# Two transformer layers on one core: layer 2's router on four column quarters and with two maxima, first expert's weights split during its attention, other orders in layer 1's attention

### Which function is being tuned?

```python
def attention(x):                       # x: (b, c, l) = (8, 256, 512)
    q = transpose(x, (2, 0, 1))         # for each of 512 columns an (8, 256) matrix
    scores = einsum('lnc,lmc->lnm', q, q) / sqrt(256)
    msg = einsum('lnm,lmc->lnc', softmax(scores), q)
    return x + transpose(msg, (1, 2, 0))

def ffn(x):                             # 8 experts, 2 for each row
    probs = softmax(x @ gate_w.T)
    top_vals, top_idx = top_k(probs, 2)
    top_vals = top_vals / sum(top_vals)
    h = silu(x @ w1[e].T) * (x @ w3[e].T)       # (rows, 800)
    return weighted sum over both experts of h @ w2[e].T
```

### What does the change do?

In layer 1's attention TensorE issues the value matmuls and the transposes of the second keys before the chunk's matmuls, VectorE takes the reciprocal before the maxima, and ScalarE copies the turned queries between the second and the third of its exponentials. The table of rows by expert is blanked at the start of layer 1's attention and not in layer 2. In layer 2 the router's four partial products go to four column quarters of TensorE and are added up by the matmul that turns them; the two chosen experts come from two maxima in place of ranks; the inverse root comes from GpSimd's power; VectorE shares the copies by entry. The first expert's weights come through two buffers and are split in across_batch, on ScalarE, GpSimd and VectorE, and the last two low parts at the start of the experts.

```diff
--- before.py
+++ after.py
+    put("fold4", p[:, None] % 32 == e[None, :])
+    put("prefer", np.tile(E - e, (P, 1)))
     return c
...
         with ExitStack() as scope:
-            room2 = sb(scope, "room2", [P, 2 * SLOT])
-            s.raw0 = sb(scope, "first_expert", [P, SLOT])
-            s.result = sb(scope, "attention_out", [P, 2 * NT * 2 * 64])
-            s.C, s.C_from = sb(scope, "consts2_sb", [P, NCONST - LAYER2_AT]), LAYER2_AT
-            s.room(room2)
+
+            sb(scope, "first_expert_place", [P, 2 * SLOT])
+            s.raw0 = sb(scope, "first_raw", [P, 2, CHUNK])
+            s.room(sb(scope, "room2", [P, 2 * SLOT + 4 * KT_PER_D * P + 2 * (FT + 1) * P - 2 * CHUNK]))
             across_batch(s)
-        with ExitStack() as scope:
-            s.W = sb(scope, "expert_weights", [P, 4 * SLOT], F32R)
-            s.xgT = sb(scope, "rows_t", [P, 2, 2, KT_PER_D * P], F32R)
-            s.actT = sb(scope, "act_t", [P, 2, (FT + 1) * P], F32R)
-            s.room(s.X[:, :, :].rearrange("p t n -> p (t n)"))
+        s.room(s.X[:, :, :].rearrange("p t n -> p (t n)"))
         s.kept = sb(ctx, "kept", [P, 2, NT, D])
...
@@ -799,25 +808,36 @@
             pe.wait_ge(roped, chunks_before(b, m, n, live))
             w.project(bb, qt)
-        if live:
-            w.score(b, m, n)
-            if chunk_here(b, m, live):
-                if m in (5, 13) and not (first and m == 5):
-                    pe.wait_ge(proj_used, b * 2 if m == 5 else b * 2 + 1)
-                w.chunk(b, m, n)
-        three = behind(3)
-        if three and (live or m < 3) and three[1] % 4 == 3:
-            w.values(three[0], three[1] // 4, n - 3)
         two = behind(2)
-        if two and (live or m < 2):
-            if kw(two[1]) == SEQ:
-
+        two = two if two and (live or m < 2) else None
+
+        def turn_second_keys():
+            if two and kw(two[1]) == SEQ:
                 if last_entry(b) and (b > LAST or m > 10):
                     pe.wait_ge(k1_out, two[0] * 8 + two[1] - 8)
                 else:
                     pe.wait_ge(q_out, min(n + PRO - 1, 16 * NB) if last_entry(b) else n + PRO - 1)
                 w.turn_p(two[1], n - 2, 1)
+
+        three = behind(3)
+
+        def values_here():
+            if three and (live or m < 3) and three[1] % 4 == 3:
+                w.values(three[0], three[1] // 4, n - 3)
+
+        if live:
+            w.score(b, m, n)
+            values_here()
+            turn_second_keys()
+            if chunk_here(b, m, live):
+                if m in (5, 13) and not (first and m == 5):
+                    pe.wait_ge(proj_used, b * 2 if m == 5 else b * 2 + 1)
+                w.chunk(b, m, n)
+        if not live:
+            values_here()
+            turn_second_keys()
+        if two:
             w.turn_p(two[1], n - 2, 0)
         if chunk_turned(b, m, live):
             w.turn_q(b, m, n)
...
@@ -826,6 +846,23 @@
         v = nc.vector
         n = b * 16 + m
         behind = parts(b, m, first)
+
+        def low_parts():
+            four = behind(4)
+            if four and four[1] % 4 == 3:
+
+                dve.wait_ge(o_out, four[0] * 4 + four[1] // 4 + 1)
+                half_of = slice(4 * P * (four[1] // 4 % 2), 4 * P * (four[1] // 4 % 2 + 1))
+                v.tensor_tensor(OT[:, LOW, half_of], psum(7), OT[:, HIGH, half_of], ALU.subtract).then_inc(o_low, 1)
+
+        one = behind(1)
+        if one and (live or m < 1):
+            dve.wait_ge(expd, n)
+            if not (isinstance(n, int) and n < 3):
+                dve.wait_ge(normed, n - 2)
+            v.reciprocal(rs[:, one[1] % 2], sm[:, one[1] % 2]).then_inc(summed, 1)
+        if not live:
+            low_parts()
         if m == 3 and live:
             if not first:
@@ -857,22 +894,12 @@
                 v.tensor_tensor(qs[:, LOW, m // 9], s.QAT[:, ds(tile, 1)].rearrange("p t n -> p (t n)"),
                                 qs[:, HIGH, m // 9], ALU.subtract).then_inc(q_low, 1)
                 tile = None
-        one = behind(1)
-        if one and (live or m < 1):
-            dve.wait_ge(expd, n)
-            if not (isinstance(n, int) and n < 3):
-                dve.wait_ge(normed, n - 2)
-            v.reciprocal(rs[:, one[1] % 2], sm[:, one[1] % 2]).then_inc(summed, 1)
+        if live:
+            low_parts()
         two = behind(2)
         if two and (live or m < 2):
             dve.wait_ge(p_turned, n - 1)
             v.tensor_copy(PT[:, pt_slot(two[1], 0)], psum(5)).then_inc(p_out, 1)
-        three = behind(3)
-        if three and (live or m < 3) and three[1] % 4 == 3:
-
-            dve.wait_ge(o_out, three[0] * 4 + three[1] // 4 + 1)
-            half_of = slice(4 * P * (three[1] // 4 % 2), 4 * P * (three[1] // 4 % 2 + 1))
-            v.tensor_tensor(OT[:, LOW, half_of], psum(7), OT[:, HIGH, half_of], ALU.subtract).then_inc(o_low, 1)
         if tile is not None:
             dve.wait_ge(x_summed, tile + 1)
...
@@ -921,11 +948,11 @@
             par, w = m % 2, kw(m)
             act.wait_ge(bias_ready, n + 1)
             for hh in range(4):
+                if hh == 2 and chunk_turned(b, m, live):
+                    q_leaves(act, m, n)
                 last = sc.activation(Pr[:, m % 4, hh, 0:w], scores_bank(m)[:, w * hh:w * hh + w], ACT.Exp,
                                      bias=nb[:, par, hh:hh + 1], accum_out=sm[:, par, hh:hh + 1])
             last.then_inc(expd, 1)
-            if chunk_turned(b, m, live):
-                q_leaves(act, m, n)
         three = behind(3)
         if three and (live or m < 3) and three[1] % 4 == 3:
             act.wait_ge(pv_done, three[0] * 4 + three[1] // 4 + 1)
...
@@ -1002,6 +1029,7 @@
         @block.gpsimd
         def _(pool):
+            nc.gpsimd.memset(zeros, 0.0).then_inc(s.zeros_ready, 1)
...
             load(0, 0)
             load(1, 1)
+            sp.wait_ge(s.zeros_ready, 1)
+            sp.dma_start(s.xs.rearrange("(n p) h -> p n h", p=P),
+                         zeros.unsqueeze(1).broadcast_to([P, NBLK, D])).then_inc(s.blank, 16)
             with sp.Fori(0, NT // 2 - 1) as i:
                 for par in range(2):
...
@@ -1059,59 +1090,70 @@
 def across_batch(s):
+
     nc, sem, psum, const, ident = s.nc, s.sem, s.psum, s.const, s.ident
-    X = s.X
-    XP = s.carve(2, D, NB)
-    XT = s.carve(2, KT_PER_D, 512)
-
-    result = s.result[:, :].rearrange("p (r t c) -> p r t c", r=2, t=NT)
+    X, xs, raw = s.X, s.xs, s.raw0
+    ROUNDS = 8
+    INV = 1.0 / math.sqrt(SEQ)
+    XP = s.carve(2, D // 16, P)
+    result = s.carve(2, NT, P)
+    LT = result.rearrange("p r t c -> p (r t c)")
+    s.C, s.C_from = s.carve(NCONST - LAYER2_AT), LAYER2_AT
...
+    xg, pt, pr = s.carve(3, 2, 4, P), s.carve(2, 4, P), s.carve(3, 4, P)
+    by_rows = XP.rearrange("p k g (b l) -> p k b g l", l=16)
+    POOL_XP = NT // 2
+    NCH = len(CHUNKS)
+    ACT_HIGH, POOL_LOW, DVE_LOW = {0: 2, 1: 3, 3: 4, 4: 5, 6: 6}, (0, 1), {1: 2, 2: 3, 4: 4}
...
     with nc.Block() as block:
         @block.sync
         def _(sp):
-            sp.dma_start(g1, s.a["gate1"]).then_inc(g1_in, 16)
-            sp.dma_start(s.C[:, :], s.a["consts"][:, LAYER2_AT:]).then_inc(consts2_in, 16)
-
-            sp.wait_ge(zeroed, 1)
-            sp.dma_start(xs.rearrange("(n p) h -> p n h", p=P),
-                         zeros.unsqueeze(1).broadcast_to([P, NBLK, D])).then_inc(blank, 16)
-            for c, (at, rows, n) in enumerate(CHUNKS):
-                bring_chunk(sp, s, 0, c, s.raw0[:, at:at + n]).then_inc(s.raw0_in, 16)
+            sp.wait_ge(zeroed, 2)
+            sp.dma_start(g1[:, :, 0:E], s.a["gate1"]).then_inc(g1_in, 16)
+            sp.dma_start(s.C, s.a["consts"][:, LAYER2_AT:]).then_inc(consts2_in, 16)
+            for c in range(NCH):
+                if c in (2, 3):
+                    sp.wait_ge(pool_low, c - 1)
+                if c >= 4:
+                    sp.wait_ge(dve_low, c - 3)
+                bring_chunk(sp, s, 0, c, raw[:, c % 2]).then_inc(s.raw0_in[c % 2], 16)
             for two in range(ROUNDS // 2):
                 sp.wait_ge(a_added, 4 * (two + 1))
                 sp.dma_start(s.messages[:, P * two:P * two + P].rearrange("(t p) h -> p t h", p=P),
@@ -1119,13 +1161,21 @@
         @block.gpsimd
         def _(pool):
-            nc.gpsimd.memset(zeros, 0.0).then_inc(zeroed, 1)
+            nc.gpsimd.memset(root, -0.5).then_inc(zeroed, 1)
+            nc.gpsimd.memset(g1, 0.0).then_inc(zeroed, 1)
+            pool.wait_ge(zeroed, 1)
+            pool.wait_ge(var_ready, 1)
+            nc.gpsimd.tensor_tensor(rs, mv[:, :, 1], root, ALU.pow).then_inc(rooted, 1)
             nc.gpsimd.memset(onesb, 1.0).then_inc(zeroed, 1)
             nc.gpsimd.memset(zerosb, 0.0).then_inc(zeroed, 1)
-            for t in range(NT):
+            for t in range(POOL_XP):
                 pool.wait_ge(xn_ready, t + 1)
-                nc.gpsimd.tensor_copy(XP[:, t % 2, :, t // 2], X[:, t]).then_inc(batched, 1)
```

(157 more changed lines are left out.)

17 lines of the change are left out of this document (11 added, 6 removed).

### What does the profiler show before the change?

One profiled execution on the slowest core, in us unless ns is written; L12 is line 12 of the kernel. 1 busy time (PEld: TensorE's weight loads), 2 busy tenths in 40 slices (PEclk: granted clock), 3 DMA queues, 4 the chain that ended last, 5 costly groups with the idle time before them and its releaser, 6 DMA issues. The chain is left out here.

```text
span 1561.3 us, 25663 instructions
## 1 busy us (share of the span) xinstructions
PE 1384.2 (89%) x8174; PEld 1148.4 (74%) x8175; DVE 718.1 (46%) x1610; ACT 566.6 (36%) x1778; POOL 620.9 (40%) x521
## 2 busy tenths in 40 slices
PE   6989899999999999999967277999999999999950
PEld 6834577777777777777634177999999999999940
DVE  6342466656565656566555173222222222222227
ACT  4421355555555555555532042111121111221124
POOL 0110254444444444444453608343645345461035
PEclk9889999999999999999978688999999999999985
DMA  8035200000000000000047446464756556564337
GB/s 278 1 86 157 68 1 15 15 13 13 13 13 13 13 13 13 13 13 19 17 163 285 173 122 212 130 212 127 246 171 208 178 154 214 181 210 143 104 113 257
DMA packets 66685, 171.47 MB, mean 110 GB/s; under 512 B 6064, under 2 KB 14656, under 8 KB 66320
## 3 DMA queue, kind: packets, MB, share of 16 engines
q0 software_dynamic: 25776, 98.73, 19.1%
q1 hardware_dynamic: 35248, 61.94, 12.2%
q10 hardware_dynamic: 5616, 10.23, 1.9%
HBM read 125.26 MB, written 45.61 MB: 109 GB/s over the span
## 5 line engine op out<-in xcount | busy, mean ns | idle before, releaser
L1625 PE MATMUL bank<-expert_weights,rows_t 128*128 x1872 | 358.5, 347 | 9.3 <-DVE rows_t L1551 9.3
L1625 PEld LDWEIGHTS bank<-expert_weights,rows_t 128*128 128x128 f32 x1872 | 340.0, 188 | 12.9 <-issue 9.7
L954 POOL TENSOR_TENSOR room<-room 128x1024 f32<-128x1024 f32 (+1 forms) x128 | 187.9, 1468 | 328.4 <-DVE room L865 328.4
L924 ACT ACTIVATE room<-bank,room 128x256 f32<-128x256 f32 (+1 forms) x512 | 208.3, 421 | 112.3 <-DVE room L849 112.0
L726 PE MATMUL bank<-room 96*128 (+2 forms) x1024 | 232.4, 347 | 0.2
L1563 DVE TENSOR_TENSOR x_keep<-x_keep,bank 128x400 f32<-128x400 f32 x78 | 44.5, 571 | 302.9 <-ACT x_keep L1502 301.5
L1057 POOL TENSOR_TENSOR expert_weights<-x_keep,expert_weights 128x1600 fp32r<-128x1600 f32 (+2 forms) x49 | 160.3, 3272 | 52.3 <-DMA expert_weights<-w 52.0
L726 PEld LDWEIGHTS bank<-room 96*128 96x128 f32 x1024 | 156.3, 192 | 27.9 <-issue 1.5
L1648 PE MATMUL bank<-expert_weights,act_t 128*128 x702 | 165.6, 389 | 1.0 <-ACT act_t L1507 1.0
L1648 PEld LDWEIGHTS bank<-expert_weights,act_t 128*128 128x128 f32 x702 | 131.5, 188 | 25.6 <-issue 1.3
L849 DVE TENSOR_REDUCE room<-bank 128x4 f32<-128x1024 f32 (+1 forms) x128 | 122.2, 955 | 57.6 <-PE bank L728 57.4
(11 more groups left out here) (235 smaller groups left out, 1882.7 us busy)
## 6 DMA issues: line engine op xcount, KB each, us to landing
x_keep<-w POOLq DMA_DIRECT2D x28, 800.0 KB, 5.1
expert_weights<-w POOLq DMA_DIRECT2D x28, 800.0 KB, 6.6
x_keep<-w POOLq DMA_DIRECT2D x14, 768.0 KB, 5.7
expert_weights<-w POOLq DMA_DIRECT2D x14, 768.0 KB, 7.3
rows_by_expert<-room SPq DMA_DIRECT2D x1, 9984.0 KB, 29.8
x_keep<-rows_by_expert SPq DMA_DIRECT2D x39, 256.0 KB, 4.2
results_by_row<-x_keep ACTq DMA_DIRECT2D x39, 256.0 KB, 4.5
room<-wo SPq DMA_DIRECT2D x16, 512.0 KB, 5.8
```

What stands on the lines that cost most here:

```text
L924: last = sc.activation(Pr[:, m % 4, hh, 0:w], scores_bank(m)[:, w * hh:w * hh + w], ACT.Exp, bias=nb[:, par, hh:hh + 1], accum_out=sm[:, p ...
L954: g.tensor_tensor(pr, pr, rs[:, one[1] % 2].unsqueeze(2).broadcast_to([P, 4, w]), ALU.mult).then_inc(normed, 1)
L1625: last = mm(psum(2 * hf + w)[:, 0:HF], xgT[:, par, of_x, P * k:P * k + P], W[:, ds(off + (of_w * SLOT + (k * 2 + w) * FF + hf * HF), HF)], ...
```

### What were the times without the change?

| | before |
|---|---|
| median of 3 executions | 1562.78 us (1562.16 to 1563.93) |
| profiled execution, its own time | 1563.16 us |
| span of the profile | 1561.3 us |
| TensorE matmul busy | 1384.2 us, 89% |
| VectorE, ScalarE, GpSimd busy | 718.1, 566.6, 620.9 us |
| mean DMA rate | 110 GB/s |

### What was predicted before the run?

TensorE was taken as nearly full in layer 1's attention, starved between the layers, and one stream later. 7 + 10 - 3 + 8.5 = 22.5 us less, about 1 us back, gave 1541 us, range 1525 to 1555.

### Faster or slower?

Faster: a run takes 3.0% less time than it did.

The changed kernel takes 1515.44 us (median of 8, 1512.96 to 1518.73) against 1562.47 us (median of 8) before: ratio 0.9697, 95% interval 0.9685 to 0.9708, 47 us faster. The forecast was 1541 us with a range of 1525 to 1555: the direction was right, the gain more than twice as large. The profiled execution took 1519.86 us with a span of 1517.9, at the upper end of the kernel's runs; the two spans differ by 43.4 us, and these are what the traces can place.

What follows compares the result with a forecast made beforehand.

Steps and rivals of the forecast that it cites:

- The attention's orders: Layer 1's attention: query transposes issued before the chunk's matmuls bring ScalarE's second-key copy forward; some 7 us of 15.3 back.
- The strongest way to the other side: Attention: reciprocal and second-key transposes ahead of the scores' work cost 0.2 us in 128 steps, 25.6 us; about 1574; slower 0.03.
- The router: Between the layers: turned logits 6 us sooner, vector operations 4 us less; slots ready near 838 instead of 848.0, 10 us earlier.
- The logits' matmuls: Router: 32 matmuls, 14.4 us of TensorE, run together in four column quarters and leave about 4 us.
- VectorE's eight new copies: Router: standing ahead of VectorE's wait for the turned logits, they hide part of the logits' about 4 us.
- The two maxima: Router: five large vector operations of about 1.23 us become ten of about 0.3, some 4 us less.
- The standstill: Attention rounds stalled until 894.4 by the scatter of 32 indirect transfers: moves 10 us earlier with the slots, doesn't vanish.
- The rounds: Attention rounds after the stall: shorter interleaved conversions fall partly inside it and add 3 us after it.
- The passage to the first expert: Last round to first expert's matmuls, 16.7 us: weights already split, about 8 us remain, so 8.5 us go.
- The blank rows: Blanking the rows beside the first attention steps costs about 1 us.
- The sum for layer 2: Layer 2's terms together, 10 less 3 and 8.5: 15.5 us of gain.

### Why was the prediction wrong in size?

**The attention's orders were sized at 7 us and gave 27.5.** This term of the sum is the failed step, and the orders are the main cause of the measured outcome: with the three orders alone the kernel before took 1535.97 in place of 1563.44 us, 27.5 of the 47 us. The mechanism that the prediction named was right: the query transposes waited for ScalarE's copy of the second keys, and the new order of TensorE brings that copy forward. The size was wrong, for two reasons given below. The prediction took the 15.3 us of idle time that one row of the page gives before the matmuls of the query transposes, and halved them because the same transposes need GpSimd's normalisation.

The mechanism in full. The second keys are keys 129 to 256, whose probabilities TensorE turns in eight of an entry's sixteen steps. The turned second keys and the turned queries go through the same PSUM bank. Before, the only matmuls between the two were the four transposes of the first keys, 0.6 us, while ScalarE's copy out of the bank takes 0.6 us and starts after the first four are done; TensorE waited for it in every step with second keys, 48 times between 240 and 700 us. Now the chunk's matmuls, 0.77 us, stand between as well, and the idle time is 0.0 us before the matmuls and 0.2 before the weight loads. Putting TensorE's order back alone cost 22.5 us and brought 12.8 and 24.0 us of the wait back.

First, the matmul's row holds only part of such a wait. TensorE's own rows show it, here for one step with second keys. In the kernel before, the eight transposes of the probabilities (second keys, then first keys) stand together, and ScalarE's copy out of the bank ends just before the query transposes begin:

```profile
482.76 1.07 PE L739 MATMUL bank<-ident_sb,room 128*128 128x128 f32 x8 [0.35 <-POOL room L954]
...
483.42 0.60 ACT L910 ACTIVATE probs_t<-bank 128x512 f32<-128x512 f32 x1 [1.29 <-PE bank L739]
```

```profile
484.07 0.64 PE L713 MATMUL bank<-ident_sb,room 128*96 128x128 f32 x4 [0.25 <-ACT probs_t L910]
```

In the kernel after (L748 are these transposes, L722 the query transposes), the chunk's three matmuls (L709) stand between the two groups of four:

```profile
471.33 0.61 PE L748 MATMUL bank<-ident_sb,room 128*128 128x128 f32 x4
471.69 0.77 PE L709 MATMUL bank<-wq_parts,q_latent_parts 128*128 128x384 f32 x3
472.30 0.60 PE L748 MATMUL bank<-ident_sb,room 128*128 128x128 f32 x4
472.73 0.60 PE L722 MATMUL bank<-ident_sb,room 128*96 128x128 f32 x4
```

From start to start, the eight transposes hold TensorE for 1.31 us before (482.76 to 484.07) and for 0.79 us after (0.36 and 0.43). Of the 0.52 us saved the row counts 0.25 as idle; the rest lay in the 1.07 us that it counts as busy.

Between 240 and 700 us the weight loads of the query transposes stood idle for 26.4 us, where the matmuls' row has 13.0. TensorE as a whole was idle 15.8 us there before (460 less 444.25 busy) and 6.4 after, which is 2.6 and 1.0 us per entry: 1.6 of the 3.7 us that an entry became shorter. Idle time of the matmuls alone was no upper bound of the gain.

Where the 3.7 us lie can be read from the starts of the score matmuls, averaged over six entries. Of the eight steps that turn second keys six are 0.50 to 0.57 us shorter and one 1.05 us; the eighth, which an output projection follows, is unchanged. Steps with value matmuls but no second keys gain nothing, so the new place of the value matmuls plays no part that can be seen. Some 0.5 us is lost again before each of an entry's two projections: TensorE waits there 5.8 us in twelve times between 240 and 700 us, where it waited 0.0 before.

Second, the new order of VectorE was treated only as a danger, as work put ahead of the scores. It is what lets TensorE's new order pay: the second keys' transposes come sooner and need the normalised probabilities, and GpSimd can't begin these before the reciprocal. With the reciprocal alone back behind the rotation the kernel took 1537.14 us, 21.7 us more, and TensorE waited 15.1 us for GpSimd between 240 and 700 us. With all of VectorE's old order it took 1546.19 us, and nothing of the attention's gain was left: layer 2 began at 801.23 us, against 801.86 in the kernel before. The prediction had named this wait as the reason to halve its term; the change held the remedy. ScalarE's order gave nothing measurable (1516.39 us without it).

**The strongest way to the other side** was a loss of 0.2 us in each of 128 steps through the reciprocal and the early transposes. It did not come: an entry of 16 steps is 3.7 us shorter. The one loss that shows is the wait before the projections, some 0.5 us in each of two places of an entry.

**The router was expected 10 us shorter and became 4.3 us shorter.** The logits' matmuls fell as forecast, from 14.4 to 4.3 us, and TensorE's stretch from the first transpose of the rows to the last logits from 28.4 to 17.6 us. Two things took 6.8 us of this back, so that the turned logits came 4.0 us sooner and not 6. The partial products come out as four blocks of rows that have to be added: the matmul that does so while turning them takes 6.1 us with 32 instructions, where the turning before took 1.2 us with 16. The granted clock fell during it (1.00, that is 2.4 GHz, from 788 to 796 us, 0.50, that is 1.2 GHz, from 799.0 to 802.9), after 22.4 us from layer 2's start in which TensorE had been busy for 15.0; the turning before ran at 1.00. How much of the 4.9 us the clock took wasn't tried. And the inverse root now comes from GpSimd, whose power takes 2.94 us:

```profile
774.76 2.94 POOL L1168 TENSOR_TENSOR room<-tables,room 128x16 f32<-128x16 f32 x1 [0.18 <-DVE tables L1244]
```

VectorE begins to normalise the rows 4.2 us after layer 2's first operation, where it was 2.4 before. The prediction had no term for it. VectorE's eight new copies hid nothing: it still waits 11.6 us for the turned logits, where it waited 10.5. The two maxima gave 0.3 us and not 4: one of the small operations took 3.61 us, as long as GpSimd's low part beside it (3.57 us); with that part moved away it took 0.29. The Trainium skill says in "SBUF — State Buffer", section "SBUF: two separate sides", that VectorE and GpSimd share a pair of ports as an exclusive lock, also for a VectorE operation with two operands in SBUF against a GpSimd operation that reads SBUF. The trace agrees: the same kind of operation took 0.29 us at 805.47, before GpSimd's part began, and 3.61 us at 805.80.

**The standstill moved and did not shrink**, as predicted: 46.5 us from the slots to its end before, 47.1 after. It ends about 4 us after the last transfer's issue in both (889.21 + 0.97 to 894.38; 858.29 + 0.96 to 863.14).

**The rounds were expected 3 us longer after it and took 5.9 us less**, so this term had the wrong sign. A round in steady state takes 5.4 us in both kernels (910.72 to 916.08 before, 879.47 to 884.82 after, the starts of the adds), so the conversions between were hidden and the shorter adds, 0.69 in place of 1.04 us, gave nothing there. What changed is that four rounds' maxima were taken before the standstill in place of three; one round fewer is left after it. Why the engines ran longer before it wasn't tried.

**The passage to the first expert** was forecast 8.5 us shorter and is 7.7: the weights' split no longer stands in it. Before, VectorE's second and third low part, 9.14 us together, ended only at 944.78 us, just when the operation began that released the first expert's matmuls. **The blank rows** were sized at 1 us of loss. With the orders alone and the blanking left in layer 2, layer 2 begins 1.2 us sooner than with the whole change (773.17 against 774.37). That fits, but one trace of each doesn't show a cost this small.

**The sum for layer 2 was right by luck.** Its terms, 10 less 3 and 8.5, were to give 15.5 us; the traces give 17.3, of which 1.4 are lost later, so 15.9. The router gave less than half of its term, and the rounds, with the wrong sign, made up for it.

### What carries over to other kernels?

When two producers share a PSUM bank, look at what stands between them in TensorE's order: it has to cover the copy out of the bank, and about half a microsecond in nearly half of 128 steps was 27 us here. Read the idle time before weight loads beside that before matmuls, and don't take the latter as the bound of a gain. If an order on one engine makes it need a result sooner, look at whether the change also makes its supplier start sooner, and size the pair together: undoing either half cost over 20 us here. And where partial products are spread over column quarters, count the matmul that adds them up: it took back 4.9 of the 10.1 us that the logits' matmuls gave, in part at the lower clock.

### What did the runs show of the hardware that was not expected?

A small VectorE operation (128x128, usually 0.29 us) that started 0.12 us after a GpSimd operation of 3.57 us lasted 3.61 us. The kernel before has the like at the start of the experts: VectorE's first low part of 128x1600, begun at 932.86 us, took 1.82 us, and the next two, begun at 935.64, took 9.14 us together while GpSimd made low parts too. The normalisation of the rows, sixteen VectorE operations of 128x512, took 1.24 us each before and 0.68 after (mean in the rows):

```profile
L1192 DVE TENSOR_SCALAR x_keep<-x_keep,tables,room 128x512 f32<-128x512 f32 x16 | 18.6, 1236 | 0.0
...
L1127 POOL COPY room<-x_keep 128x512 f32<-128x512 f32 x16 | 20.1, 1396 | 2.4 <-DVE x_keep L1192 2.4
```

```profile
L1250 DVE TENSOR_SCALAR x_keep<-x_keep,tables,room 128x512 f32<-128x512 f32 x16 | 9.7, 682 | 0.0
...
L1173 POOL COPY room<-x_keep 128x512 f32<-128x512 f32 x8 | 6.1, 811 | 1.2 <-DVE x_keep L1250 1.2
```

GpSimd's copies beside them were 16 with single values scattered before and are 8 with runs of sixteen values now, and the 10 MB of zeros no longer leave at that time; which of these did it wasn't tried. GpSimd issued its 32 indirect transfers from 848.97 to 890.18 us before, one every 1.28 us. In the second half of that time the other engines stood still, with nothing to wait for that the profile names: TensorE, VectorE and ScalarE did nothing from 870.0 to 894.3 us. ScalarE waited 34.5 us for "remote" in one place before, and 23.6 us after, where TensorE still did 17 matmuls between 841 and 863 us. What holds them is open.
